# Scatter columns and context work moved between stages, and the shared experts' up product in three float32r passes, in a graph transformer layer

**Profiler page.** One profiled execution on the slowest core, in us unless ns is written; L12 is line 12 of the kernel. 1 busy time (PEld: TensorE's weight loads), 2 busy tenths in 40 slices (PEclk: granted clock), 3 DMA queues, 4 the chain that ended last, 5 costly groups with the idle time before them and its releaser, 6 DMA issues. The chain is left out here.

```text
span 4493.1 us, 58279 instructions
## 1 busy us (share of the span) xinstructions
PE 3830.1 (85%) x12545; PEld 1915.3 (43%) x12546; DVE 2705.9 (60%) x5610; ACT 580.4 (13%) x1082; POOL 2616.3 (58%) x2629
## 2 busy tenths in 40 slices
PE   7979988887878568888888888888799994888886
PEld 3114444444444233333333333333455552677775
DVE  6974544443434258887887778877444446755553
ACT  0001211111111110000000000000111111144443
POOL 2747777777777737777777777777000003166664
PEclk5569999999999779999999999999899996999999
DMA  0011111111111037777777777777111113176665
GB/s 19 3 67 58 35 52 29 57 29 39 48 29 57 20 107 226 228 225 222 226 224 227 224 223 226 225 227 217 71 61 56 59 59 122 41 131 124 125 124 97
DMA packets 261398, 521.24 MB, mean 116 GB/s; under 512 B 73893, under 2 KB 111525, under 8 KB 258922
## 3 DMA queue, kind: packets, MB, share of 16 engines
q0 software_dynamic: 157440, 375.68, 31.8%
q1 hardware_dynamic: 103786, 143.93, 9.4%
HBM read 414.46 MB, written 104.97 MB: 116 GB/s over the span
## 5 line engine op out<-in xcount | busy, mean ns | idle before, releaser
L844 POOL DMA_INDIRECT rows<-h_dram,idx x1152 | 1115.2, 968 | 376.2 <-issue 260.2
L931 PE MATMUL sums<-rows,onehot 128*128 128x512 f32 x2304 | 1109.0, 612 | 185.3 <-DMA rows<-h_dram,idx 147.0
L518 POOL DMA_INDIRECT recs_dram<-rec,place_i x960 | 937.0, 976 | 310.1 <-issue 310.0
L878 DVE TENSOR_TENSOR y<-y,sums 128x512 f32 x1152 | 791.8, 687 | 241.4 <-PE sums L931 117.6
L931 PEld LDWEIGHTS sums<-rows,onehot 128*128 128x128 f32 x2304 | 402.3, 190 | 881.2 <-DVE onehot L859 426.2
L859 DVE TENSOR_SCALAR onehot<-iota_f,dw 128x128 f32<-128x128 f32 x1157 | 414.4, 359 | 0.0
L1015 POOL TENSOR_TENSOR rstd<-mv,half 128x4 f32<-128x4 f32 x16 | 16.2, 1011 | 525.1 <-DVE mv L1036 525.1
L1440 POOL DMA_INDIRECT out<-w,ids x136 | 215.9, 1587 | 124.5 <-DMA out<-w,ids 81.9
L1148 PE MATMUL up<-tT,w 128*128 128x512 f32 x512 | 256.4, 665 | 0.0
L1429 POOL DMA_INDIRECT dst_w<-yn_dram,ids x136 | 134.7, 990 | 204.1 <-DVE part_r L1475 89.9
L1022 ACT ACTIVATE pr<-logit 128x32 f32<-128x32 f32 x16 | 3.7, 229 | 1807.1 <-DVE logit L1066 1807.1
(11 more groups left out here) (288 smaller groups left out, 4925.8 us busy)
## 6 DMA issues: line engine op xcount, KB each, us to landing
xin<-in_x SPq DMA_DIRECT2D x18, 1024.0 KB, 8.0
rows<-h_dram,idx POOLq DMA_INDIRECT x1152, 3.7
recs_dram<-rec,place_i POOLq DMA_INDIRECT x1088
qT_sb<-qT_dram SPq DMA_DIRECT2D x65, 256.0 KB, 4.0
xs<-in_x SPq DMA_DIRECT2D x65, 256.0 KB, 5.1
qT_dram<-qT SPq DMA_DIRECT2D x16, 1024.0 KB, 4.0
h_dram<-h_sb SPq DMA_DIRECT2D x16, 1024.0 KB, 5.3
yn_dram<-dst_w SPq DMA_DIRECT2D x64, 256.0 KB, 2.1
```

Source lines behind the costliest of these rows:

```text
L518: pool.indirect_dma_start(out=A["recs"][:, :], out_offset=bass.IndirectOffsetOnAxis(ap=T.place[:, c:c + 1], axis=0), in_=T.rec[:, c, :], i ...
L844: pool.indirect_dma_start(out=rows[:, slot, :], out_offset=None, in_=A["h"][:, :], in_offset=bass.IndirectOffsetOnAxis(ap=idx[:, u, c:c + ...
L878: nc.vector.tensor_tensor(y[:, t, :], y[:, t, :], sums[:, s % ARING, :], ALU.add).then_inc(S["n_y"], 1)
L931: ins = nc.tensor.matmul(sums[:, s % ARING, :], onehot[:, s % ARING, :], rows[:, s % GRING, :], start=True, stop=True)
```

**Old kernel.**

| what | value |
|---|---|
| time, median of 3 runs | 4488.52 us |
| profiled execution: its own time, its span | 4494.78 us, 4493.1 us |
| busy share of the span: TensorE, VectorE, ScalarE, GpSimd | 85%, 60%, 13%, 58% |
| mean granted TensorE clock, share of full speed | 0.917 |
| 304 to 1480 us, 1176 us of the key stage: TensorE busy | 1036.38 us |
| VectorE's normalised tile of the key stage (L568): idle before it, until GpSimd's rstd L510 | 227.1 us |
| float32 up product of the shared stage (L1148), 512 records | 256.4 us busy |
| routed stage, chain of waits: six float32r products of 128x512 (L1577), together | 1.63 to 1.66 us |

**Computes.**

```python
xn = layernorm(x)
h = xn @ gnn_weight.T
gnn = segment_sum(edge_weight[:, None] * h[dst], src, 8192)   # row = src, col = dst
q, k, v = heads(xn @ w_qkv)                                   # 8 heads of 64
context = softmax(elu(k) + 1, over nodes).T @ v
mix = (softmax(q, in head) @ context) @ w_proj + b_proj
x = x + gnn + mix
t = layernorm(x)
shared = sum(gelu(t @ sw1.T + sb1) @ sw2.T) + sb2.sum()       # 2 experts
logits = t @ gate_w.T + gate_b                                # top 2 of softmax
routed = sum over top 2 of weight * (gelu(t @ rw1.T + rb1) @ rw2.T + rb2)
out = x + shared + routed
```

**Patch.** Six columns' units instead of four (192 scatters) go out in the rank stage, and the last 32 in the edge stage, ahead of the load of the sorted records; the key stage no longer waits for the landings. The context stage is merged into the edge stage, between the first products and the table products. In the shared stage the weights `w1` and `gate_wT` and the turned rows are split into a float32r high part and the rest; the up product has three passes (high x low, low x high, high x high) and the logits three as well, two of them in one matmul of 16 columns. The turned rows are in one buffer of two parts instead of two buffers, and ScalarE makes the high part. In the routed stage VectorE keeps the expert numbers in registers from tile to tile and takes a tile's factors one tile earlier. Buffers of several stages share memory, which adds no instructions.

```diff
-EARLY = 4
+EARLY = 6
+LATE = 32
...
+def scatter_columns(pool, A, T, S, lo, hi):
+    for c in range(lo, hi):
+        pool.indirect_dma_start(out=A["recs"][:, :], out_offset=bass.IndirectOffsetOnAxis(ap=T.place[:, c:c + 1], axis=0),
+                                in_=T.rec[:, c, :], in_offset=None).then_inc(S["scat"][c % 2], 16)
...
# edges_stage
             def _(sp):
+                sp.dma_start(bias[:, :], ...).then_inc(S["n_bias"], 16)
+                sp.dma_start(w_p[:, :, :], ...).then_inc(S["c_load"], 16)
+                for h in range(2):
+                    sp.wait_ge(S["scat"][h], 16 * ROWS // 2)
...
             def _(pool):
+                scatter_columns(pool, A, T, S, ROWS - LATE, ROWS)
                 for i, (p, g) in enumerate(parts):
...
             def _(dve):
                 nc.vector.tensor_scalar(past[:, :], step_f[0:TILES, :], cum[:, 0:1], None, ALU.is_ge).then_inc(S["d_dv2"], 1)
-                dve.wait_ge(S["d_load"], 32)
-                for a in range(2):
-                    for p, g in parts:
-                        nc.vector.tensor_scalar(plane[p, a, g, :], raw[p, g, :, a], -MID, None, ALU.add).then_inc(S["d_plane"], 1)
+                nc.vector.memset(ctxT[:, :, :], 0.0).then_inc(S["c_dve"], 1)
+                nc.vector.reciprocal(inv[:, :], T.ksum[:, :]).then_inc(S["c_dve"], 1)
+                dve.wait_ge(S["c_dve"], 2)
+                for j in range(K):
+                    nc.vector.tensor_scalar(T.ctx[:, j, :], T.ctx[:, j, :], inv[:, j:j + 1], None, ALU.mult).then_inc(S["c_dve"], 1)
...
+                for j in range(K):
+                    dve.wait_ge(S["c_mm"], j + 1)
+                    nc.vector.tensor_tensor(T.mix[:, j, :], m_ps[:, j, :], part[:, :], ALU.add).then_inc(S["c_dve"], 1)
+                dve.wait_ge(S["d_load"], 32)
+                for a in range(2):
+                    for p, g in parts:
+                        nc.vector.tensor_scalar(plane[p, a, g, :], raw[p, g, :, a], -MID, None, ALU.add).then_inc(S["d_plane"], 1)
...
             def _(pe):
+                for j in range(K):
+                    nc.tensor.matmul(m_ps[:, j, :], ctxT[:, j, :], w_p[:, j, :], start=True, stop=True).then_inc(S["c_mm"], 1)
+                pe.wait_ge(S["c_dve"], 3 + 4 * K)
                 pe.wait_ge(S["d_pick"], GROUPS)
                 pe.wait_ge(S["d_plane"], 6)
...
# keys_stage
-                for c in range(EARLY * UNIT, ROWS):
+                for c in range(EARLY * UNIT, ROWS - LATE):
+                    scatter_columns(pool, A, T, S, c, c + 1)
                     block_no, at = divmod(c - EARLY * UNIT - POWER_AT, PER_BLOCK)
-                    if block_no >= 0 and at == 0:
+                    if at == 0 and 0 <= block_no < BLOCKS - 1:
                         power(block_no + 2)
-                for h in range(2):
-                    pool.wait_ge(S["scat"][h], 16 * (ROWS - EARLY * UNIT) // 2 + (16 * EARLY * UNIT if h == 0 else 0))
...
# shared_stage
-        tT = sb("tT", [P, 2, K, BLK * P])
+        w1h = sb("w1h_s", [P, SHARED, K, FF], F32R)
+        w1l = sb("w1l_s", [P, SHARED, K, FF], F32R)
+        tT = sb("tT", [P, 2, K, BLK * P], F32R)
+        gwr = sb("gwr", [P, K, 2 * ROUTED], F32R)
+        PARTS = ((0, 1), (1, 0), (0, 0))
...
             def _(act):
-                act.wait_ge(S["x_par"], 16 * 7)
-                for n in turns(act, BLOCKS):
+                act.wait_ge(S["x_par"], 16 * 5)
+                nc.scalar.copy(w1h..., w1...).then_inc(S["x_high"], 1)
+                nc.scalar.copy(gwr[:, :, 0:ROUTED], gw[:, :, :]).then_inc(S["x_high"], 1)
+                def rows_high(m):
+                    for a in range(BLK):
+                        act.wait_ge(S["tr2_done"], m * BLK + a + 1)
+                        nc.scalar.copy(tT[:, 0, :, a * P:(a + 1) * P], tr[:, a % 2, :]...).then_inc(S["tTh"], 1)
+                rows_high(0)
+                for n, last in turns_and_last(act, BLOCKS):
...
+                    if not last:
+                        rows_high(n + 1)
...
             def _(dve):
-                    nc.vector.tensor_copy(tT[:, slot, :, a * P:(a + 1) * P], tr[:, a % 2, :]...).then_inc(S["tT"], 1)
+                    dve.wait_ge(S["tTh"], m * BLK + a + 1)
+                    nc.vector.tensor_tensor(tT[:, 1, :, a * P:(a + 1) * P], tr[:, a % 2, :]...,
+                                            tT[:, 0, :, a * P:(a + 1) * P].bitcast(F32), ALU.subtract).then_inc(S["tT"], 1)
...
             def _(pe):
-                            ins = nc.tensor.matmul(gp[:, a * ROUTED:(a + 1) * ROUTED], tT[:, slot, k, a * P:(a + 1) * P], gw[:, k, :], ...)
+                            for l in ((0, 1) if k == 0 else (1, 0)):
+                                w = (2 - l) * ROUTED
+                                ins = nc.tensor.matmul(gp[:, a * 2 * ROUTED:a * 2 * ROUTED + w], tT[:, l, k, a * P:(a + 1) * P], gwr[:, k, 0:w], ...)
...
-                                for k in range(K):
-                                    ins = nc.tensor.matmul(up[:, c, :], w1[:, e, k, c * P:(c + 1) * P], tT[:, u, k, :], ...)
+                                for i, (l, h) in enumerate(PARTS):
+                                    for k in range(K):
+                                        ins = nc.tensor.matmul(up[:, c, :], (w1h, w1l)[h][:, e, k, c * P:(c + 1) * P], tT[:, l, k, :], ...)
...
# routed_stage, VectorE
                 def factor(j, u, e):
-                    dve.wait_ge(S["s_up"], j + 1)
+                    dve.wait_ge(S["s_tr"], j + 1)
...
+                factor(0, 0, expert(0))
                 for j, it, u in four(dve):
+                    if u == 0:
+                        es = {back: expert(j + back) for back in (-2, -1, 0) if not isinstance(j, int) or j + back >= 0}
+                    else:
+                        es = {back: es[back + 1] for back in (-2, -1, 0) if back + 1 in es}
                     if not (isinstance(j, int) and j < 2):
-                        sums_out(j - 2, u + 2, expert(j - 2))
+                        sums_out(j - 2, u + 2, es[-2])
                     if not (isinstance(j, int) and j == LAST):
+                        es[1] = expert(j + 1)
                         rows_low(j + 1, u + 1)
                     if not (isinstance(j, int) and j == 0):
                         h_low(j - 1, u + 3)
-                    e = expert(j)
-                    bias(j, u, e)
-                    factor(j, u, e)
+                    if not (isinstance(j, int) and j == LAST):
+                        factor(j + 1, u + 1, es[1])
+                    bias(j, u, es[0])
```

More of the change, by code:

```diff
@@ L168, in _ @@
                     wait_apart(pool, S["pool_passed"], S["ring"], n + 1)
[L169 to L173, removed]
+                    scatter_columns(pool, A, T, S, n * UNIT, (n + 1) * UNIT)
             @block.vector
@@ L314, in edges_stage @@
         tile_f = sb("tile_f", [1, ALL_STEPS])
+        w_p = sb("w_p", [P, K, D])
+        inv = sb("inv", [P, K])
+        bias = sb("bias_c", [P, D])
+        part = sb("bias_8", [P, D])
+        ctxT = sb("ctxT", [P, K, P])
+        t_ps = pb("t_ps", [P, 512])
         wide = pb("wide", [P, 6 * 512])
+        m_ps = wide[:, 0:K * 512].rearrange("p (k d) -> p k d", k=K)
         low, high = wide[:, 0:3 * 512], wide[:, 3 * 512:6 * 512]
@@ L322, in _ @@
             def _(sp):
+                sp.dma_start(bias[:, :], A["b_proj"].rearrange("(o d) -> o d", o=1).broadcast_to([P, D])).then_inc(S["n_bias"], 16)
+                sp.dma_start(w_p[:, :, :], A["w_proj"].rearrange("(k p) n -> p k n", p=P)).then_inc(S["c_load"], 16)
+                for h in range(2):
+                    sp.wait_ge(S["scat"][h], 16 * ROWS // 2)
                 v = A["recs"].rearrange("(r c) w -> r c w", c=P)
@@ L385, in _ @@
                 link(nc.vector.tensor_scalar(tile_f[:, :], low[0:1, 0:ALL_STEPS], float(TILES - 1), None, ALU.min))
-                nc.vector.tensor_copy(T.tile_of[:, :], tile_f[:, :])
+                nc.vector.sem_inc(S["d_dv2"], 1)
+                dve.wait_ge(S["c_tr"], 1)
+                for j in range(K):
+                    for h in range(2):
+                        s = slice(h * HD, (h + 1) * HD)
+                        nc.vector.tensor_copy(ctxT[s, j, s], t_ps[s, j * P + h * HD:j * P + (h + 1) * HD]).then_inc(S["c_dve"], 1)
+                dve.wait_ge(S["n_bias"], 16)
+                nc.vector.tensor_scalar(part[:, :], bias[:, :], 1.0 / HEADS, None, ALU.mult).then_inc(S["c_dve"], 1)
                 for g in range(GROUPS):
@@ L390, in _ @@
                                             ALU.is_equal).then_inc(S["d_pick"], 1)
+                dve.wait_ge(S["c_dve"], 3 + 3 * K)
+                for j in range(K):
[5 more added lines that the diff above has]
+                        nc.vector.tensor_scalar(plane[p, a, g, :], raw[p, g, :, a], -MID, None, ALU.add).then_inc(S["d_plane"], 1)
+                nc.vector.tensor_copy(T.tile_of[:, :], tile_f[:, :])
```

(124 more changed lines are left out.)

**Estimate beforehand.** GpSimd's one-after-another scatters set the pace ahead of the node stage, TensorE that of the routed stage; 4488.5 - 54 (node stage starts earlier) - 17 (shared stage) + 5 (routed stage) = 4422 us, range 4385 to 4458.

**After the run.** The edit saved 2.3% of the run time.

The changed kernel takes 4384.89 us (median of 4 runs, 4384.08 to 4385.68) against 4487.98 us: a ratio of 0.977, 95% interval 0.9753 to 0.9787. The forecast was 4422 us, 4385 to 4458: the way was right, the size was not, and the time lies just under the range. The profiled execution has a span of 4383.6 us, 109.5 us less than the 4493.1 of before; 6 us of that are no gain, since the profiled execution of before took 4494.78 us against the median of 4487.98, and that of the changed kernel 4385.68.

The account below looks back on a forecast made before the run.

Parts of the forecast that it names:

- The scatters of the edge records: Ahead of the node stage: GpSimd's scatters at about 1.32 us each set the pace; moving them starts the node stage 54 us earlier.
- the key stage's first reciprocal deviation: Rank stage into key stage: 64 more early scatters (84 us), 37 us of idle filled, so the rank stage ends 47 us later.
- the edge stage began at 1498.2 and not 1495: End of the key stage: 96 scatters fewer save 126 us, so it ends near 1574 + 47 - 126 = 1495 us.
- the price of a float32r pass: Shared stage, up product: three float32r passes at 0.27 us take 0.82 against 0.87 us, 14 us back over 256 products.
- The logits: Shared stage: the logits give back perhaps 8 us.
- the start of the stage: Shared stage: splitting weights and the first tiles costs 5 us.
- The routed stage: Routed stage: TensorE sets its pace; four loads bunch at each turn of VectorE's loop, about 5 us worse in all.
- The strongest way to the other side: Routed stage: bunched loads hold back the hidden rows' low part 2 us at each of 34 turns, 68 us; kernel at 4491 us.

**Why the forecast had the right sign and was 37 us short.**

The main cause of the measured outcome: the change took 103 us (109.5 between the two traces), about half ahead of the node stage and half in the shared stage. Undone alone, the shared stage costs 58 us (4443.2 against 4384.9 us); put alone into the kernel before, it gains 54.6 us (4433.7 against 4488.3 us).

**The scatters of the edge records: right, with some luck in the sum.** The forecast said that GpSimd's chain of 1088 scatters, 1.32 us each, paces everything ahead of the node stage, that 64 of them would fill the 37 us that it idles at the end of the rank stage, and that the node stage would begin 54 us earlier. It begins 56.0 us earlier (1585.9 against 1641.9 us). With four early units instead of six the changed kernel took 4419.6 us, 35 us more, and the idle 38.7 us at the end of the rank stage was back. With no scatters left to the edge stage it took 4400.0 us, 15 more. In the traces the node stage began 32.7 and 11.4 us later than in the changed kernel. The rest of the 56 us, some 12, was not tried by itself. About half of it is the context work inside the edge stage: with no scatters in it the merged stage took 61.4 us, the two stages of before 67.4. Within the sum, errors partly cancel: the key stage's first reciprocal deviation came 51.7 us later and not 47, the edge stage began at 1498.2 and not 1495, and it took 87.7 us and not 92.

**The shared stage: the failed step is the price of a float32r pass.** The mechanism, three cheaper passes for one float32 product, was right, but the gain was put at 17 us for the stage and 54.5 were measured. The forecast took 0.87 us for a float32 product over 512 columns and 0.82 us for three float32r passes at 0.27 us each, so 14 us over 256 products. At full clock the records give 0.855 us (two records 0.4275 us apart) and 0.683 us (three matmuls 0.2275 us apart). That is 0.172 us a product, 44 us in all and not 14, and it shows as 33.4 us from block to block before and 30.6 after. The 0.27 came from dividing 1.63 us, the time of six float32r products of the routed stage from the first start to the last end, by six: the last record alone lasts 0.39 us, of which 0.23 would have been its share, and the second starts 0.31 us after the first, while the later ones are 0.231 apart. The table products (108 of them in 27.05 us, 0.25 each) gave no better price, as they mix widths and include weight loads of 64 rows. Starts of neighbouring records, not ends, give the pace. A fourth pass, 16 more matmuls a block, confirmed it: it moved each level of the block time by 3.6 us, 0.2275 us for each of them.

The Trainium skill, "FP8 and Floating Point Precision", section "TensorE Precision Notes", says that a true float32 product takes four passes through the array; the trace agrees, since 0.855 us is four times 512 columns at 2.4 GHz (0.213 us). Its page "TensorE: Matmul & The Clock Gate", section "Wait — 56ns, not 53.3ns?", has 215.7 ns from start to start for 512 columns at the full clock; this case's float32r matmuls, each with its own weight load, stood 227.5 ns apart, and the measured number is used here.

**The clock: not in the forecast.** The time from one block of the shared stage to the next comes in levels. Before, of fifteen such times one was 33.4 us, at a granted clock of 2.4 GHz throughout; thirteen were 35.1 to 36.8, with a part at 1.2 GHz, and the first 39.2. After, six of fifteen are at the full clock (30.6 us), eight take 32.2 to 33.8, and the first 35.4. The windows view of the changed kernel shows one block of each kind (columns: us, busy time of each engine, then PEclk, DMA share, GB/s): the same work, 3.3 us more, clock 0.90 instead of 1.00.

```profile
3345.20:3375.70 30.50, 30.16 (x130) 20.18 (x129) 15.78 (x49) 7.79 (x11) 1.01 (x1) 1.00 0.19 69
3214.70:3248.50 33.80, 33.46 (x129) 22.76 (x128) 15.78 (x49) 7.79 (x11) 1.01 (x1) 0.90 0.18 63
```

This gave about 13 us: the mean from block to block fell by 3.6 us (36.03 to 32.41) and not by 2.8. Nor is six a fixed number: four other kernels with the same three passes, but changed elsewhere, had seven or eight blocks at 30.6 us. It is no property of the passes alone: a fourth pass, which makes the blocks longer, left one block of fifteen at the full clock and cost 71 us instead of 58.

**The logits and the start of the stage.** The forecast gave the logits 8 us. They gave nothing: they have 32 records before and after, from their start to that of the up product are 3.5 us before and 3.9 after, and the 2.8 us between full-clock blocks are those of the up product alone (13.81 to 11.03). The start of the stage was put at 5 us more; 4.1 were measured (24.9 to 29.0 us until the first logits).

**The routed stage: right in sign, and near in size.** The forecast was 5 us slower, because three value loads at the head of each turn of VectorE's loop, and a fourth before the next tile's rows, bunch there. The stage took 7.3 us more, and with VectorE's old program back in the changed kernel 8.5 less (610.3 against 618.8 us). That run put back the order of the factors too, so the loads are the likely cause and not one shown alone. The strongest way to the other side, 2 us held back at each of 34 turns, had the mechanism and eight times the size: VectorE does wait up to 2.9 us at 30 of the turns, but TensorE idles at its own loop end at the same time, and 0.25 us a turn are left.

**What to carry to other kernels.**

Take the pace of a pipelined engine from the starts of neighbouring records of one shape; a group's time divided by its count adds the last one's latency and mixes shapes, and here that hid two thirds of the up product's gain. When a chain of issues on one engine runs through several stages, look for its idle time at the stage borders and move links of the chain into it. Price a change to a stage at both clock levels, since a few us more or less in a loop can change how many of its turns run partly at the half clock: here it was nine of fifteen with three passes and fourteen with four.

**What the runs showed of the hardware that was not expected.**

In the shared stage the clock falls although TensorE is hardly idle: 33.46 of 33.80 us busy in the slower block shown above. It falls in the logits, 32 records of 16 and 8 columns: in each of the eight slower blocks of the changed kernel the granted clock drops 2.8 to 3.8 us after their start. The six full-clock blocks have the same logits and no drop. In the two rows below, from the changed kernel, the logits of one block take 5.06 us, already slower than the 4.04 of a full-clock block, and the first four up matmuls take 2.05 us instead of 1.19.

```profile
3180.94 5.06 PE L1147 MATMUL gp<-gwr,tT 128*128 128x16 f32 x32
3185.85 2.05 PE L1165 MATMUL up<-tT,w1l_s 128*128 128x512 f32 x4
```

The Trainium skill, "TensorE: Matmul & The Clock Gate", section "What's actually happening", names the same two levels, 1.2 and 2.4 GHz, and puts the lower one down to how busy TensorE has been. The trace agrees on the levels; why the clock drops in the logits of some blocks and not of others stays open, and no run here took the logits away.

The mean granted clock of a whole run says little about its time: it was 0.963 in the changed kernel, 0.918 in the one with four early units and 0.922 in the one with VectorE's old routed program, which was the fastest. The two last-named differ from the first mainly in the first three of 40 slices, the rank stage, where the page of the changed kernel has 9 and theirs has 5. That 9 is no faster clock. The windows view from 20 to 300 us, the changed kernel first, then the one with the old routed program, has the same busy time at 1.00 and at 0.50, and the rank stage's matmuls of 128x512 last 1017 ns in both:

```profile
20.00:300.00 280.00, 236.39 (x906) 1.00 0.03 3
```

```profile
20.00:300.00 280.00, 236.29 (x906) 0.50 0.03 3
```

```profile
L284 PE MATMUL ps_r<-hot_tiles,before 128*128 128x512 f16 x8 | 8.1, 1017 | 15.8 <-issue 15.8
```

The first record of the clock in the changed kernel's trace is at 367.7 us, in the other at 16.7 us, and a stretch without a record counts as full clock. So a granted clock is to be read beside the durations of like matmuls.
